# Ramp and first turn reordered: an image load, splits, a constants load and set-up copies moved

**Profile.** How to read it: one execution, slowest core, us unless ns; L and a number is a source line. 1 busy time by engine, 2 the same in 40 slices (tenths; PEclk the granted TensorE clock), 3 DMA queues, 4 the chain that set the end, 5 groups by cost and what they waited for, 6 DMA issues and landing times.

```text
span 266.0 us, 5790 instructions; the slowest of 8 cores (258.0 to 266.0 us)
## 1 busy us (share of the span) xinstructions
PE 232.5 (87%) x2230; PEld 171.5 (64%) x2230; DVE 194.9 (73%) x370; ACT 161.4 (61%) x290; POOL 101.1 (38%) x164
## 2 busy tenths in 40 slices
PE   5798977939698955999999999889999898999992
PEld 1444464727376835787875888667778686787761
DVE  1046793835969952989985899999758959967962
ACT  1313752686567840898493599855768878955510
POOL 0000035459728330369345075592762272240000
PEclk9999997989889995899999999999999869999999
DMA  6930258972012994010299500204994000003003
GB/s 142 256 138 2 69 138 239 199 148 81 1 79 90 243 216 87 2 80 2 99 249 225 143 2 0 81 1 156 221 215 124 2 0 4 2 0 83 0 2 79
DMA packets 11756, 25.97 MB, mean 98 GB/s; under 512 B 1360, under 2 KB 6608, under 8 KB 11600
## 3 DMA queue, kind: packets, MB, share of 16 engines
q1 hardware_dynamic: 11728, 25.59, 37.8%
HBM read 17.19 MB, written 8.39 MB: 96 GB/s over the span
## 4 chain that ended last, share of the span: by engine, by line
PE 49%; DMA 11%; DVE 10%; ACT 9%; SPq 6%; issue 5%; POOL 0%; ACTq 0%; DVEq 0%; POOLq 0%
PE s_ps L618 8%; DMA qk_op<-qk_rows 8%; PE t_ps L629 8%; PE o_ps L640 5%; PE s_ps L621 3%; PE a_ps L524 3%; PE a_ps L662 3%; SPq L427 3%; ACT probT L867 3%; DMA qk_rows<-qk_blocks 2%; PE a_ps L563 2%; SPq L428 2%; PE a_ps L596 2%; PE a_ps L597 2%; PE m_ps L578 2%
## 5 line engine op out<-in xcount | busy, mean ns | idle before, releaser
L1239 DVE TENSOR_REDUCE smax<-s_ps 128x8 f32<-128x512 f32 x64 | 43.5, 679 | 25.5 <-PE s_ps L621 25.4
L861 ACT ACTIVATE prob<-prob 128x512 f32<-128x512 f32 x64 | 40.4, 632 | 27.7 <-DVE prob L1248 27.3
L618 PE MATMUL s_ps<-c_first,c_middle 128*128 128x128 f32 x256 | 43.7, 296 | 13.1 <-DMA qk_op<-qk_rows 12.9
L867 ACT ACTIVATE probT<-t_ps 128x512 f32<-128x512 f32 x64 | 37.9, 592 | 20.0 <-PE t_ps L629 19.6
L1248 DVE TENSOR_TENSOR prob<-s_ps,smax 128x512 f32<-128x512 f32 x64 | 44.3, 692 | 2.2
L618 PEld LDWEIGHTS s_ps<-c_first,c_middle 128*128 128x128 f32 x256 | 30.3, 152 | 23.7 <-DMA qk_op<-qk_rows 13.9
L629 PE MATMUL t_ps<-c_first,prob 128*128 128x128 f32 x256 | 40.5, 282 | 4.8 <-ACT probT L867 4.8
L629 PEld LDWEIGHTS t_ps<-c_first,prob 128*128 128x128 f32 x256 | 28.1, 145 | 6.5 <-issue 5.5
L640 PE MATMUL o_ps<-probT,v_op 128*32 128x128 f32 x512 | 27.9, 291 | 0.3 <-ACT probT L867 0.3
L621 PE MATMUL s_ps<-qk_op 96*128 96x128 bf16 x256 | 26.0, 226 | 0.0
L621 PEld LDWEIGHTS s_ps<-qk_op 96*128 96x128 bf16 x256 | 20.9, 102 | 1.0
(11 more groups left out here) (154 smaller groups left out, 449.4 us busy)
## 6 DMA issues: line engine op xcount, KB each, us to landing
qk_op<-qk_rows SPq DMA_DIRECT2D x24, 256.0 KB, 8.9
qk_rows<-qk_blocks SPq DMA_DIRECT2D x9, 512.0 KB, 2.9
qk_op<-qk_rows SPq DMA_DIRECT2D x6, 512.0 KB, 8.1
out<-out_sb SPq DMA_DIRECT2D x8, 256.0 KB, 6.4
xin<-x SPq DMA_DIRECT2D x6, 256.0 KB, 8.6
qk_op<-qk_rows SPq DMA_DIRECT2D x8, 192.0 KB, 6.0
qk_rows<-qk_blocks SPq DMA_DIRECT2D x3, 384.0 KB, 4.9
c_last<-in_last SPq DMA_DIRECT2D x1, 1105.0 KB, 12.0
```

The costliest lines, as they stand in the source:

```text
L618: mm(o[:, r * P:(r + 1) * P], pos_turned, cs["ident"][:, :], is_transpose=True, start=r == 0, stop=False, skip_group_check=True)
L861: a(prob[:, u % RING, :], prob[:, u % RING, :], ACT.Exp).then_inc(sm["prob_ready"], 1)
L867: a(probT[:, u % 2, :], t_ps[:, :], ACT.Copy).then_inc(sm["probT_ready"], 1)
L1239: st.did(v_.tensor_reduce(smax[:, u % 2, :], seg, AX.X, ALU.max))
```

**Timings so far.**

- time, median of 3 runs: 267.56 us (266.5 to 267.81)
- the profiled execution's own time: 267.82 us
- its span, slowest core (core 1): 266.0 us
- spans of the eight cores: 258.0 to 266.0 us
- TensorE matmul busy: 232.5 us (87%)
- VectorE, ScalarE, GpSimd busy: 194.9, 161.4, 101.1 us

**Reference program.**

```python
x = x + conv3x3(sign(_gn(x)), sign(L0_conv_w))      # _gn: each channel of an image normalised over its 64x64 pixels
y = _gn(x)
# channels 0..15: 8x8 windows, 4 heads, softmax(q k^T / 2 + pos_emb) v
# channels 16..31: rfft2; amplitude and phase each scaled and shifted per channel; irfft2; abs
x = x + cat(local, global) @ proj_w.T + proj_b
```

**Change tried.**

- The load of image 2 is issued behind the constants, no longer behind the spread of image 0.
- The pack "first" (it holds `ident`) is issued from ScalarE's queue.
- The copies into `v_op` and `b_v_wide` go from VectorE to GpSimd; ScalarE no longer waits for them ahead of image 0's q and k.
- `conv_w`'s signs are taken behind image 0's; fewer `warm` matmuls stand ahead of two steps; `select(0)` and `transpose_z(0)` stand ahead of image 1's convolution.
- In turn 0 GpSimd does `other_parts` of image 1 ahead of `quotient` and `phase` of image 0, and VectorE's `blocks` of image 1 stand at unit 3 and not at units 5, 7 and 10.

```diff
--- before.py
+++ after.py
@@ -325,7 +325,7 @@
         NEG_MEANS, MEAN1, VAR1 = slice(0, S), S, S + 1
         v_ps = m_ps[:, BANK - HALF_CH * 32:BANK]
 
-        names = """early_in const_in pool_step dve_step act_set dve_set bias_done ones_ready
+        names = """early_in const_in pool_step dve_step conv_w_ready qk_bias_ready dve_set v_ones_ready b_v_ready bias_done ones_ready
             even_xin_in odd_xin_in xt_done x0_ready mean_done neg_mean_ready sign_ready edges_ready conv_done x1_ready 
             bn_ready smean_done dev_ready svar_done vareps_ready rstd_ready xn_ready
             qk_done qkf_ready part1_ready rest_ready part2_ready part3_ready blocks_ready blocks0_out blocks1_out blocks2_out even_rows_in odd_rows_in sel_done xw_ready v_done v_ready
@@ -440,15 +440,15 @@
                 sp.dma_start(packs[pack][:, :], const[pack]).then_inc(sm[signal], 16)
 
             load_image(0)
-            load("first", "early_in")
             sp.dma_start(conv_raw, const["weights"]).then_inc(sm["conv_in"], 16)
             load_image(1)
             load("middle", "mid_in")
             load("last", "const_in")
+            load_image(2)
             for i in range(B):
                 for n in pieces(i):
                     spread_rows(n)
-                if i + 2 < B:
+                if 0 < i < B - 2:
                     load_image(i + 2)
                 if i >= 2:
                     store(i - 2)
@@ -491,7 +491,7 @@
 
                 pe.wait_ge(sm["sign_ready"], S * i + s + 1)
                 if i == 0 and s == 0:
-                    pe.wait_ge(sm["act_set"], 1)
+                    pe.wait_ge(sm["conv_w_ready"], 1)
                     pe.wait_ge(sm["dve_set"], 2)
                 take_bank(("t", s) if i == 1 else s, "x1_ready", S * i + s + 1)
                 X = 1 + s
@@ -678,7 +678,7 @@
                 transpose_in(0)
                 warm(4)
                 mean(0)
-                warm(8)
+                warm(3)
                 for s in range(S):
                     conv(0, s)
                 transpose_in(1)
@@ -687,23 +687,24 @@
                 mean_of_means(0)
                 warm(4)
                 mean_of_squares(0)
-                warm(8)
+                warm(6)
                 project_qk(0)
+                pe.wait_ge(sm["mid_in"], 16)
+                select(0)
+                transpose_z(0)
                 for s in range(S):
                     conv(1, s)
-                set_up()
-                select(0)
-                transpose_z(0)
                 dft_rows(0)
                 values(0, 0)
                 dft_cols(0, 0)
                 dft_cols(0, 1)
+                set_up()
                 warm(4)
+                mean_of_means(1)
+                warm(2)
+                mean_of_squares(1)
                 scores(0, 0)
-                mean_of_means(1)
                 warm(4, 1)
-                mean_of_squares(1)
-                warm(6, 1)
                 project_qk(1)
 
             def turn(prev, cur, nxt, nx2):
@@ -751,9 +752,8 @@
 
             def set_up():
 
-                pe.wait_ge(sm["mid_in"], 16)
                 pe.wait_ge(sm["const_in"], 16)
-                pe.wait_ge(sm["dve_set"], 5)
+                pe.wait_ge(sm["b_v_ready"], 1)
                 mm(o_ps[0][:, 0:C], b_v_wide[:, :], cs["wa"][:, 0:C], start=True, stop=True).then_inc(sm["bias_done"], 1)
 
             pe.wait_ge(sm["ones_ready"], 1)
@@ -888,16 +888,22 @@
 
             def ramp():
                 take_image(0)
+                set_up()
+                act.wait_ge(sm["dve_set"], 2)
                 sign(0)
+                act.wait_ge(sm["conv_in"], 16)
+                a(conv_w[:, :], conv_raw, ACT.Sign).then_inc(sm["conv_w_ready"], 1)
                 take_image(1)
                 sign(1)
-                set_up()
+                act.wait_ge(sm["qk_bias_ready"], 1)
                 for n in pieces(0):
                     take_qk(n)
                     first_part(n)
                 take_xw(0)
                 take_z(0)
                 take_u(0)
+                act.wait_ge(sm["mid_in"], 16)
+                act.wait_ge(sm["v_ones_ready"], 2)
                 take_values(0, 0)
                 take_cosines(0)
                 amplitude(0)
@@ -936,15 +942,10 @@
 
             def set_up():
 
-                act.wait_ge(sm["mid_in"], 16)
-                act.wait_ge(sm["const_in"], 16)
-                a(qk_bias[:, :], cs["b_qk"][:, :], ACT.Copy, scale=cs["qk_scale"][:, 0:1]).then_inc(sm["act_set"], 1)
-                act.wait_ge(sm["act_set"], 2)
-                act.wait_ge(sm["dve_set"], 5)
-
-            act.wait_ge(sm["conv_in"], 16)
-            a(conv_w[:, :], conv_raw, ACT.Sign).then_inc(sm["act_set"], 1)
-            act.wait_ge(sm["dve_set"], 2)
+                act.wait_ge(sm["early_in"], 16)
+                a(qk_bias[:, :], cs["b_qk"][:, :], ACT.Copy, scale=cs["qk_scale"][:, 0:1]).then_inc(sm["qk_bias_ready"], 1)
+
+            act.dma_start(packs["first"][:, :], const["first"]).then_inc(sm["early_in"], 16)
             all_turns(ramp, turn)
 
 
@@ -1066,20 +1067,21 @@
 
             def ramp():
                 rstd_of(0)
+                set_up()
                 alternating(0)
                 pool.wait_ge(sm["const_in"], 16)
                 st.then(times(cs["amp_w"], cs["amp_w"], 0.5))
+                rstd_of(1)
                 squares(0)
-                rstd_of(1)
                 amplitudes(0)
 
             def turn(prev, cur, nxt, nx2):
-                if cur is not None:
+                if cur == 0:
+                    other_parts(nxt)
                     quotient(cur)
-                if cur == 0:
                     phase(cur)
-                    other_parts(nxt)
                 elif cur is not None:
+                    quotient(cur)
                     if nxt is not None:
                         other_parts(nxt)
                     phase(cur)
@@ -1094,6 +1096,15 @@
                 if nxt is not None:
                     amplitudes(nxt)
 
+            def set_up():
+
+                pool.wait_ge(sm["mid_in"], 16)
+                for half in range(2):
+                    copy(v_op[:, :, half * HALF_CH:(half + 1) * HALF_CH, :],
+                         cs["v_ones"][:, half * 32:(half + 1) * 32].unsqueeze(1).unsqueeze(1).to_broadcast([P, R, HALF_CH, 32]),
+                         ).then_inc(sm["v_ones_ready"], 1)
+                copy(b_v_wide[:, :], cs["b_v"][:, :].to_broadcast([P, P])).then_inc(sm["b_v_ready"], 1)
+
             nc.gpsimd.memset(ones[:, :], 1.0).then_inc(sm["ones_ready"], 1)
             st.did(nc.gpsimd.memset(minus_half[:, :], -0.5))
             st.settle()
@@ -1296,16 +1307,16 @@
                 deviation(0)
                 variance(0)
                 normalise(0)
+                first, rest = pieces(0)
+                parts_at_once(first)
                 edges(1)
-                set_up()
-                for n in pieces(0):
-                    parts_at_once(n)
+                parts_at_once(rest)
                 residual(1, 0)
                 residual(1, 1)
                 gather_stats(1)
-                take_spectrum(0)
                 deviation(1)
                 variance(1)
+                take_spectrum(0)
                 half_turns(0)
                 normalise(1)
                 whole_bias()
@@ -1323,9 +1334,9 @@
                 run(last, at(5, 5, 7), prev, lambda: divide(prev, 1))
                 run(side, at(5, 5, 6), prev, lambda: invert_sums(prev, 1, 0))
                 run(side, at(5, 5, 7), prev, lambda: invert_sums(prev, 1, 1))
-                run(first, at(5, 3, 3), nxt, lambda: blocks(nxt + 1, 0))
-                run(side, at(7, 6, 6), nxt, lambda: blocks(nxt + 1, 1))
-                run(last, at(10, 6, 6), nxt, lambda: blocks(nxt + 1, 2))
+                run(first, at(3, 3, 3), nxt, lambda: blocks(nxt + 1, 0))
+                run(side, at(3, 6, 6), nxt, lambda: blocks(nxt + 1, 1))
+                run(last, at(3, 6, 6), nxt, lambda: blocks(nxt + 1, 2))
                 run(last, 5, nx2, lambda: negative_mean(nx2))
                 run(side, 6, nx2, lambda: edges(nx2))
                 run(first, at(8, 8, 10), prev, lambda: finish(prev, 0))
@@ -1354,16 +1365,6 @@
                     for step in last.get(u, []):
                         step()
 
-            def set_up():
-
-                dve.wait_ge(sm["mid_in"], 16)
-                dve.wait_ge(sm["const_in"], 16)
-                for half in range(2):
-                    v_.tensor_copy(v_op[:, :, half * HALF_CH:(half + 1) * HALF_CH, :],
-                                   cs["v_ones"][:, half * 32:(half + 1) * 32].unsqueeze(1).unsqueeze(1).to_broadcast([P, R, HALF_CH, 32]),
-                                   ).then_inc(sm["dve_set"], 1)
-
-                v_.tensor_copy(b_v_wide[:, :], cs["b_v"][:, :].to_broadcast([P, P])).then_inc(sm["dve_set"], 1)
             def whole_bias():
 
```

**Estimate beforehand.** Up to 103 us the spread of q and k through DRAM, not TensorE's work, was taken as the bound. 6.3 + 3 + 0.7 = 10 us off 267.6 us gave 257.6 us; predicted 257.5 us, range 252.5 to 262.5.

**Outcome.** Run time went down by 3.9%.

The change made the kernel faster: 256.12 us (median of 4 runs, 255.52 to 258.36) against 267.17 us for the kernel before (266.5 to 267.81). The ratio is 0.9605, 95% interval 0.9567 to 0.9643. The profiled execution took 256.07 us; its slowest core, core 6, has a span of 254.3 us (core 1 before: 266.0 us). The cores lie between 248.5 and 254.3 us.

What follows compares the result with a forecast made beforehand.

Steps and rivals of the forecast that it cites:

- The splits of image 1 ahead of the phase: Start of turn 1: splits start about 12 us earlier, reads land near 82 us, TensorE's 6.3 us wait goes.
- A spared slow restart in turn 1: Start of turn 1: TensorE's slow restart is spared, counted as 0.7 us.
- Ramp and unit 4 together: Ramp and the wait ahead of unit 4 of turn 0: 3 us gained together.
- the 1.20 us removed from VectorE: Ramp: VectorE's copies into v_op lay on the chain with 1.20 us and leave it.
- constants and shorter warm-up: Ramp: the constants and the shorter warm-up give perhaps another 1.5 us.
- the image load taken out of the crowded stretch: Ahead of unit 4 of turn 0: image 2's load leaves the crowded stretch; no size of its own.
- ScalarE waits for the quotient behind the splits: Turn 0, ahead of the arctangent near 54.11 us: quotient follows splits on GpSimd, ScalarE waits, holding down unit 4's gain.
- the way to a slower kernel: Slowed splits hold VectorE at unit 3, ScalarE at arctangent some 8 us; turn 1 waits: 270 us; slower by over 0.5%: 0.04.

**Why the prediction came out as it did.**

The main cause is as predicted, and the time of 256.12 us lies 1.4 us from the 257.5 us that was forecast; but two terms of the sum were wrong by 2 to 3 us each, in opposite directions.

- **The splits of image 1 ahead of the phase: the wait of 6.3 us at turn 1 was to go.** Right, and this is the main cause of the gain. The order of GpSimd and the slots of VectorE's blocks, moved alone in the old kernel, give 255.43 us; with them alone put back the new kernel takes 267.44 us, no different from the old one (ratio 0.999 to 1.0061). The wait ahead of image 1's first scores, a median 6.2 us over the cores, is zero. Blocks were forecast to be out near 57 us and were at 58.46 us on the slowest core; the reads were to land near 82 us at the latest and landed at 78.2 us, 16 us before they were wanted.
- **A spared slow restart in turn 1, 0.7 us.** Mis-sized: it was 2.8 us by the median. The forecast gave no working for its 0.7 us. Before, the whole first stretch behind the wait, 3.90 us, ran at a granted clock of 0.50, with all its matmuls stretched (1.81 against 1.00 us for one group), and the next 4.30 us at 0.76. The Trainium skill, "TensorE: Matmul & The Clock Gate", section "What's actually happening", states two clock levels, 1.2 and 2.4 GHz, set by how busy the engine has been; the granted clocks of 0.50 behind the idle stretch and 1.00 without it agree.
- **Ramp and unit 4 together, 3 us.** This step failed: by the median unit 4 of turn 0 starts at 56.4 us against 56.6 us. The copies taken off VectorE's path came to stand on GpSimd beside VectorE's normalise, which took 2.45 us instead of 1.00 us. TensorE waited 2.14 us for it, and on four of the eight cores the 32 matmuls behind that wait took 2.74 to 3.47 us instead of 1.93 us, at the lower clock for part of them or all (0.53 over the 3.47 us). The first store of image 0 went out 1.0 us later than before and not earlier (28.92 against 27.92 us). With the copies done earlier on GpSimd, in its idle time, the store goes out at 26.79 us, unit 4 starts at 54.7 us and the kernel takes 254.18 us: 1.9 of the 3 us. The forecast counted the 1.20 us removed from VectorE and did not ask what VectorE would be doing beside the copies.

  Its two terms for the ramp were also too large without the overlap: constants and shorter warm-up were to give perhaps 1.5 us, and GpSimd's rstd of image 0 starts 0.4 us earlier (21.4 against 21.8 us); for the copies 1.20 us were counted, and with the copies done early the store follows the start of the normalise 0.7 us sooner than before (4.84 against 5.52 us). What the image load taken out of the crowded stretch gives is not settled: 258.07 us with it put back against 256.12 us, and in the old kernel, beside the moved splits, 254.89 us with it moved against 255.43 us, with overlapping intervals both times.

  The Trainium skill, "SBUF — State Buffer", section "SBUF: two separate sides", states that GpSimd and VectorE's two-port instructions take a shared pair of ports by an exclusive lock, the loser blocking wholly. The rows agree in kind: VectorE's pair grew by 1.45 us, while GpSimd's two copies took 2.22 us beside it and 2.08 to 2.12 us on five cores with the copies done early. That this instruction runs in such a mode no run here shows.
- **ScalarE waits for the quotient behind the splits.** Right, and on the slowest core it held nothing up: 1.88 us of idle, hidden by TensorE's own wait for unit 4. On two of the eight cores TensorE then waited 0.95 and 0.73 us for ScalarE. As the way to a slower kernel this wait had been named together with VectorE held at unit 3 by splits that VectorE would slow; the rows show the reverse, GpSimd's third split at 2.12 us as before (2.13 us) and VectorE's blocks stretched. A stall does come when the blocks stay at their old units while the splits move: 272.98 us, with GpSimd idle 5.99 us for the blocks, ScalarE 6.44 us for the quotient and TensorE 3.70 us for ScalarE.
- **The sum.** 10 us were forecast; the median core gained 9.5 us and the slowest 11.7 us in the profiled executions, and the time 11.05 us. That it came so near owes something to luck: the two wrong terms offset each other to within about 1 us, 2.8 us too much against 2.1 us too little.

What stays open: in every kernel with the new ramp the first read follows the first store later, 2.97 us or more by the median against 1.9 us with the old ramp, and moving the copies did not cure it (2.97 us). The store itself lands later. Two stretches of the kernel after, from that store to the read, show it: core 4, 29.3 to 33.0 us, where the read follows after 3.62 us, and then core 5, 29.5 to 31.5 us, where it follows after 1.90 us (queue, kind: packets, MB, share; then the issues, with the median us to landing at the end):

```profile
q8 instruction: 1, 0.02, 2.6%
...
qk_rows<-qk_blocks SPq DMA_DIRECT2D x3, 128.0 KB, 2.9
```

```profile
qk_rows<-qk_blocks SPq DMA_DIRECT2D x3, 128.0 KB, 1.7
```

On core 4 one packet of the kind "instruction", 16 KB, moves from 30.24 to 31.79 us, behind the store's issue at 29.36 us; on core 5 it had ended at 26.62 us. So it is in all 64 traces of a core (eight kernels): where such a packet starts between the store's issue and its landing, the read follows after 2.81 to 3.86 us (30 traces, all with the new ramp), and in the other 34 after 1.89 to 1.91 us. That this packet is the cause, and why it comes then, was not tested.

**What to carry to other kernels.**

When an engine's in-order program holds up a transfer that a later stage will wait for, move the transfer's producers ahead of work whose result is wanted later, and move all of them: the chain here ran through GpSimd, VectorE's slots and back, and the move on GpSimd alone was worse than none (272.98 us). Price a wait of TensorE, removed or new, with the slow stretch behind it as well. Before moving work from VectorE to GpSimd, look at what VectorE does in that moment, and put it where GpSimd idles and nothing waits for the VectorE instruction beside it.

**What the runs showed that I had not expected.**

Two copies of 128x1024 float32 on GpSimd stretched two VectorE instructions of 128x512 beside them from 1.00 to 2.45 us, and were themselves hardly longer: 2.22 us against 2.08 to 2.12 us on five cores with the copies done early. A stretch of VectorE shows again at unit 3, where its last four blocks took 3.50 us beside GpSimd's third split, quotient and phase; before, a pair of them took 0.91 us. On the slowest core TensorE was waiting for a transfer through almost all of it. On other cores unit 4 starts earlier (52.6 us on core 0), and what the stretch costs there was not tested.
